# Five more normalised tiles transposed by DMA, and the first square roots ahead of GpSimd's waits for the value weights

**Profile.** The page is one execution under the profiler, slowest core; times in us unless marked ns, Lnnn a source line. Parts: engine busy times, 40 slices in busy tenths (PEclk is TensorE's granted clock), DMA queues, the critical chain, the costliest instruction groups (busy, mean ns, idle before and its releaser), DMA issues.

```text
span 2404.8 us, 36570 instructions; the slowest of 8 cores (2396.0 to 2404.8 us)
## 1 busy us (share of the span) xinstructions
PE 2345.9 (98%) x11904; PEld 1110.1 (46%) x11904; DVE 1276.1 (53%) x2458; ACT 789.7 (33%) x1648; POOL 193.0 (8%) x313
## 2 busy tenths in 40 slices
PE   3999999999999999999999999999999999999998
PEld 2554555555444444444444444444444444444443
DVE  4521677778334676767665512166666656561212
ACT  2542788888322323232323000013333333310000
POOL 1110000000000100000000011020000000000101
PEclk9999999999999999999999999999999999999999
DMA  7720566794456799999964479795444444446885
GB/s 176 186 68 1 96 136 132 143 183 118 167 163 187 161 180 168 184 175 184 169 127 105 136 171 229 222 175 92 88 88 88 88 88 88 88 131 170 200 229 102
DMA packets 151493, 341.61 MB, mean 142 GB/s; under 512 B 18312, under 2 KB 57864, under 8 KB 147216
## 3 DMA queue, kind: packets, MB, share of 16 engines
q0 software_dynamic: 46272, 155.67, 39.9%
q1 hardware_dynamic: 102928, 179.42, 23.7%
q10 hardware_dynamic: 2112, 4.19, 0.6%
HBM read 396.32 MB, written 78.12 MB: 197 GB/s over the span
## 4 chain that ended last, share of the span: by engine, by line
PE 93%; DMA 3%; DVE 1%; issue 1%; ACT 1%; SPq 0%; POOL 0%; DVEq 0%; POOLq 0%; ACTq 0%
PE pb L654 44%; PE pb L734 21%; PE pb L551 8%; PE pb L535 8%; PE pb L487 3%; PE pb L500 3%; PE pb L573 1%; PE pb L587 1%; PE pb L746 1%; DMA dnsums<-dsum 1%; DMA xb<-xo 1%; DMA wot<-wot 1%; PE pb L473 1%; PE pb L641 0%; PE pb L609 0%
## 5 line engine op out<-in xcount | busy, mean ns | idle before, releaser
L654 PE MATMUL pb<-xh,wraw 128*128 128x512 f16 x2816 | 636.7, 379 | 0.0
L654 PE MATMUL pb<-xh,wsum 128*128 128x512 f16 x2112 | 486.5, 380 | 2.8 <-ACT ev L1290 2.8
L654 PEld LDWEIGHTS pb<-xh,wraw 128*128 128x128 f16 x2816 | 275.6, 98 | 332.3 <-issue 0.6
L654 PEld LDWEIGHTS pb<-xh,wsum 128*128 128x128 f16 x2112 | 206.9, 98 | 253.1 <-issue 4.9
L734 PE MATMUL pb<-dring,h 128*128 128x512 f16 x1408 | 305.9, 379 | 0.0
L535 PE MATMUL pb<-xg,wqb 128*128 128x512 f16 x1024 | 237.6, 379 | 2.8 <-ACT qao L1182 2.8
L551 PE MATMUL pb<-wot,qao 128*128 128x512 f16 x1024 | 227.6, 379 | 2.6 <-DMA wot<-wot 1.4
L734 PEld LDWEIGHTS pb<-dring,h 128*128 128x128 f16 x1408 | 137.7, 98 | 166.2
L734 PE MATMUL pb<-dring,hs 128*128 128x512 f16 x968 | 210.7, 379 | 0.0
L1290 ACT COPY ev<-pb 128x512 f32<-128x512 f32 x88 | 51.5, 585 | 393.0 <-PE pb L654 380.2
L979 DVE TENSOR_TENSOR ev<-ev,ev 128x512 f32<-128x512 f32 x88 | 60.9, 692 | 205.6 <-ACT ev L1302 205.6
(11 more groups left out here) (128 smaller groups left out, 2494.0 us busy)
## 6 DMA issues: line engine op xcount, KB each, us to landing
dring<-dnsums SPq DMA_DIRECT2D x297, 256.0 KB, 4.5
wraw<-gt POOLq DMA_DIRECT2D x44, 1024.0 KB, 9.7
wraw<-ut POOLq DMA_DIRECT2D x44, 1024.0 KB, 9.3
draw<-dnt POOLq DMA_DIRECT2D x44, 512.0 KB, 10.4
dnsums<-dsum SPq DMA_DIRECT2D x44, 512.0 KB, 10.1
dnsums<-draw SPq DMA_DIRECT2D x44, 384.0 KB, 8.4
xb<-xo SPq DMA_DIRECT2D x32, 512.0 KB, 8.6
x1t<-xo SPq DMA_DIRECT2D x16, 1024.0 KB, 7.8
```

The source lines that it names most:

```text
L654: i = pe.matmul(ph(bank), lhsT=w[:, c, :], rhs=x[:, :, c, :], start=(first and c == 0), stop=(c == 7), skip_group_check=True)
```

**Old kernel.**

- time, median of 3 runs: 2408.46 us (2405.75 to 2498.2)
- profiled execution: its time / span of its slowest core: 2406.44 / 2404.8 us
- TensorE busy: 2345.9 us, 98% of the span
- VectorE / ScalarE / GpSimd busy: 53% / 33% / 8%
- chain that ended last: TensorE 93%, DMA 3%, DVE 1%, ScalarE 1%
- TensorE waits by their releaser, longest in total: 35.6 us for DVE's `xnst` (longest 28.2), 2.8 us for ScalarE's `qao`, 2.8 us for ScalarE's `ev`

**Computes.**

```python
x = x + attn(layernorm(x), wq, wk, wv, wo)     # 16 heads, 4 key/value heads, width 2048
h = layernorm(x)
g = (h @ gate_w.T) * gate_s                     # 2048 -> 5632
u = (h @ up_w.T) * up_s
x = x + ((silu(g) * u) @ down_w.T) * down_s
```

**Modification.** In the second norm, tiles 3 to 7 are transposed by DMA as tiles 0 to 2 were. The normalisation of tile 15 moves on ScalarE from ahead of the first quartet to behind its third evacuation. In the first norm, GpSimd issues the loads of the value weights from inside its loop of roots: the first part after the roots of tiles 0 and 1, the other three after that of tile 2. SyncE's loads of x at steps 4 and 5 wait for one part of the value weights less. ScalarE does one Identity on a single column ahead of the first tile.

```diff
-    T_FIRST = 3
+    T_FIRST = 8
@@ x_sums
                 dve.wait_ge(m_xnt, 32 * T_FIRST)
-                dve.wait_ge(a_xt, 2 * (8 - T_FIRST))
@@ ScalarE
+        act.wait_ge(m_const, 16)
+        act.activation(stats[:, 20:21], cst_sb[:, 1:2], AF.Identity)
         for i in range(4):
             ln1_apply(i)
             ln1_evacuate(i)
@@
         for t in range(O_IN // 4, NT):
-            ln2_apply(t)
             if t < NT - 1:
-                xt_copies(t)
+                ln2_apply(t)
+                if t >= T_FIRST:
+                    xt_copies(t)
@@ gu_quartet
             act.copy(ev_z5[m], ph(Z)).then_inc(a_sn, 1)
+            if Q == 0:
+                ln2_apply(NT - 1)
@@ SyncE
-            if i == 4:
-                sp_.wait_ge(m_wv[2], 16)
-            if i == 5:
-                sp_.wait_ge(m_wv[3], 16)
+            if i in (4, 5):
+                sp_.wait_ge(m_wv[i - 3], 16)
@@
-                sp_.dma_start_transpose(out=xA11[0][:, t, :, :], in_=xnt[:, 0:1024]).then_inc(m_xnt, 16)
-                sp_.dma_start_transpose(out=xA12[0][:, t, :, :], in_=xnt[:, 1024:2048]).then_inc(m_xnt, 16)
+                for hf in range(2):
+                    x = ((xA11, xA12), (xA21, xA22))[t // 4][hf][0]
+                    sp_.dma_start_transpose(out=x[:, t % 4, :, :], in_=xnt[:, 1024 * hf:1024 * hf + 1024]
+                                            ).then_inc(m_xnt, 16)
@@ GpSimd
-        for i in range(4):
-            if i < 2:
-                pool.wait_ge(m_y[(1, 3)[i]], 16)
-            pool.dma_start(out=wvt_sb[:, 4 * i:4 * i + 4, :], in_=dwvt[:, 4 * i:4 * i + 4, :],
-                           max_dma_last_dim=8192).then_inc(m_wv[i], 16)
+        def wv_load(i):
+            pool.dma_start(out=wvt_sb[:, 4 * i:4 * i + 4, :], in_=dwvt[:, 4 * i:4 * i + 4, :],
+                           max_dma_last_dim=8192).then_inc(m_wv[i], 16)
         pool.wait_ge(m_const, 16)
         for i in range(NBT):
+            if i == 2:
+                pool.wait_ge(m_y[2], 16)
+                wv_load(0)
+            if i == 3:
+                pool.wait_ge(m_y[3], 16)
+                for k in range(1, 4):
+                    wv_load(k)
```

**Predicted.** The prediction took TensorE to bound the kernel nearly everywhere. Savings of 13 us (start), 4.4 us (output projection) and 4.1 us (first quartet) sum to 21.5 us off about 2407: 2386 us predicted, between 2378 and 2400.

**Outcome.** The kernel now needs 0.79% less time.

The kernel takes 2387.95 us against 2407.57 us of the kernel before, 19.6 us less: ratio 0.9921, 95% interval 0.9898 to 0.9943. Now and then a run of either kernel is slow, with a lower granted clock on the cores of a die or of both, as one of the four was here on each side; so the ratios, and all times from here on, are of the fast runs alone, whose medians are 2387.62 and 2406.67 us, 19.05 us apart. The forecast was 2386 us, between 2378 and 2400.

The account below looks back on a forecast made before the run.

Parts of the forecast that it names:

- The start: First norm's start: roots issued first bring the end near 42 us, 16 us earlier; less 3 us given back, 13 us remain.
- the landing of the last value weights: Start: the value weights' last part ends last and lands where it did before, as the same bytes move.
- 3 us off for tiles and key weights that land late: Start: 3 us given back for x tiles 5 to 9 and key weights, which must land sooner in the same queues.
- The landing at 37.6 us: Start, kernel before: SyncE's load at 37.6 us stood behind the last value weights, which so landed just before.
- the 42 of the forecast: Start: sixteen matmuls of the last value-weight part, about 3.5 us, put the end near 42 us, 16 us earlier.
- Transposed by about 29 us: Start: with the roots first, the first four tiles should be transposed by about 29 us, against 43.6 us for the last before.
- The output projection: Output projection: each tile TensorE no longer transposes saves 0.89 us, five tiles 4.4 us.
- The condition: Output projection: a DMA transpose must fit the 14.7 us of a tile; the three of before landed in 3.2 us.
- The first quartet: First quartet: a 2.76 us wait and eight matmuls' slowness (3.55 us, not 1.9) go, less some 0.3 us block sum: 4.1 us.
- The strongest way to the other side: DMA transposes, queued behind stores and weight loads, take 20 us a tile, stall `xnt` some 8 us five times: near 2426 us.
- The sum forecast: Whole kernel: 13 at the start, 4.4 in the output projection and 4.1 in the first quartet, 21.5 us off about 2407.

**Why the prediction came out as it did.**

The main cause of the gain is GpSimd's order of work at the start. In the kernel before, the statistics of the first tile were ready at 9.4 us, and GpSimd, which held waits for later tiles and the loads of the value weights ahead of its first root, took that root at 25.9 us; everything of the first four tiles stood behind it. With that reordering alone the kernel took 2394.83 us, 11.8 less than the 2406.61 us of the kernel before in those runs, of 19.05 us for the whole change. With the five DMA transposes alone it took 2401.97 us, 4.6 less, and with tile 15's normalisation moved alone 2402.72 us, 3.9 less. The three sum to 20.3 us, and the whole change gives 19.05: they add up within the intervals, as each takes time out of a different stretch of the same TensorE chain.

Point by point:

- The start was put at 13 us and measured at 12.3 us to the first query matmul, but the way to that number failed, and that it came out near is luck. The forecast left the landing of the last value weights where it was, had them end last with 16 matmuls behind them, and so had the values of the first four tiles end 16 us earlier; it then took 3 us off for tiles and key weights that land late. The landing did stay: the last part landed at 35.4 us on the mean of the cores, and at 34.9 before. But it is not what ends last. TensorE waits for the first part of the value weights, 4.0 us on the slowest core, and on no core for a later one; it came to the last part at 41.2 us on that core, where it had landed at 33.3. What ends last is the chain over the transposes of the last of the first four tiles, with 56 of TensorE's own 64 value matmuls behind it, about 12.1 us at 0.216 us each, on which the forecast put no time. On the mean of the cores those transposes end at 31.6 us instead of 43.6, 12.1 earlier, the stretch from there to the end of the values takes 13.0 us instead of 13.3, and so the values end 12.4 us earlier and not 16. Nothing went on late tiles and key weights: from the end of the sink tile's values to the first query matmul it is 122.5 us, and 122.3 before. So a gross gain some 3.6 us too large and a loss of 3 us that did not come nearly cancelled. (The landing at 37.6 us and 3.5 us of matmuls also make 41.1 us and not the 42 of the forecast.)
- "Transposed by about 29 us" was 31.0 us on the slowest core, because TensorE, too, works in order: the transposes of the third of these tiles stood behind its wait for the first weights. With those put ahead of the wait, the values behind the last tile's transposes began at 28.7 us on the median core instead of 31.1, with no wait for a value weight. The 43.6 us that the forecast set against its 29 is where those transposes start in the kernel before; on that core they end at 45.4.
- The output projection, 0.89 us a tile and 4.4 us for five: the DMA transposes alone took 4.3 us out of it on the mean. The condition, that a transpose fits the 14.7 us of a tile, held with room: 3.2 us to landing, 3.4 at most. The Trainium skill ("Advanced Engine Details and Errata", section X-Bar Transpose (TRN2)) says that transposing DMAs run as fast as plain ones here. The trace does not speak against it, though it has no plain copy between the same places: a plain 256 KB load of the down weights from memory lands in 4.6 us on the median, and a transpose of as many bytes, within the chip, in 3.2.
- The first quartet, 4.1 us: 3.7 us on the mean with tile 15's normalisation moved alone. The wait of 2.76 us went, and DVE's block sum took 0.39 us back, where 0.3 was forecast. The eight matmuls behind the wait take 1.89 us now on every core; the forecast set that against the 3.55 us of the slowest core, and the mean before was 3.15, as one core ran them in 1.89 already.
- The strongest way to the other side, DMA transposes of 20 us that stall the one buffer, did not occur. (Its 8 us a tile was not worked out: 20 less the 14.7 us of a tile is 5.3.)

The sum forecast was 21.5 us and the mean end of the cores came 19.4 us earlier: 0.7 less at the start, 0.8 less in the output projection and first quartet, and most of the rest in the down products. There the slowest core waits 2.5 us for its ring of weights, on a stretch where the kernel before had no such wait on any core, and needs 1074.5 us to the end, where the slowest core of before needed 1071.7.

**What to carry to other kernels.**

An engine that is 8% busy can hold a whole start if its queue has waits for other things ahead of the first small result that all others need: look for the time between the statistics and the root, not at the engine's share. When such a delay goes, ask what work of the bounding engine stands behind the last piece that moved; that stretch (13.3 us before and 13.0 after, on the mean of the cores) goes along nearly unchanged, and the gain is how far the piece moved. Read such times as means over the cores: the slowest core of one run and of the next need not be the same, and here their starts differ by some us. Gains in separate stretches of one engine's chain added up here within the noise, so each can be timed alone.

**What the runs showed that was not expected.**

GpSimd now issues the first part of the value weights 3.6 us later than before, on the mean of the cores, and it lands only 0.4 us later (23.1 us against 22.7); the last part, too, lands within 0.5 us of where it did. So the loads lost next to nothing by standing behind the first roots.

The first matmuls behind TensorE's wait of 4.0 us are as far apart as at its lower clock: eight in 3.57 us at 22.6 us, about 0.43 us from one to the next, against sixteen in 3.62 us later, about 0.22 us apart. The Trainium skill ("TensorE: Matmul & The Clock Gate", Part 1) gives 426.7 ns from start to start for 512 columns at 1.2 GHz and 215.7 ns at 2.4 GHz; the trace agrees. The granted clock of the profile does not show all of this: it reads 1.00 from 22.5 to 24 us and 0.50 from 32 to 33 us, where the matmuls are 0.43 us apart as well. The start of the kernel after, by stretches, has these columns: stretch and its length, busy time of TensorE, its weight loads, VectorE, ScalarE and GpSimd with their instructions, granted clock, DMA share, GB/s.

```profile
0.00:62.00 62.00, 38.26 (x224) 20.33 (x225) 34.94 (x66) 26.10 (x31) 12.97 (x31) 0.92 0.94 225
...
22.50:24.00 1.50, 1.42 (x4) 0.58 (x5) 1.48 (x3) 0.00 (x0) 0.00 (x0) 1.00 0.58 98
...
32.00:33.00 1.00, 1.00 (x4) 0.41 (x3) 0.99 (x2) 0.12 (x1) 0.00 (x0) 0.50 0.66 156
```

The first 62 us of the kernel before:

```profile
0.00:62.00 62.00, 22.99 (x152) 13.06 (x152) 25.54 (x49) 18.85 (x22) 9.92 (x26) 0.97 0.73 171
```

The granted clock of these 62 us is no lower for the change: 0.92 to 0.97 from core to core after, 0.91 to 0.97 before. The DMA engines are now busy 92% of them on the mean of the cores instead of 75%, so that stretch has less room left than it had.

TensorE's waits for the ring of down weights, far from any of the edits, appear on two cores after the change, on two with the roots alone, on four with the DMA transposes alone and on four with the whole change and tile 2's transposes ahead, and on none before or with tile 15's move alone. One profile of each does not tell whether the edits cause them or chance does; that stays open.
